# Rope sums moved from GpSimd to VectorE, and the low parts of a group divided by halves

## What was changed

VectorE's steps become 8 and 10 to 15 in groups 0 to 29 (before: 2, 4, 6, 8, 10, 12, and also 14 in groups 14 to 29); GpSimd makes the low parts of steps 0 to 7 and 9. The rope sums of groups 2 to 31, made beside groups 0 to 29, go to VectorE at the same steps, behind its scan. The eight sums ahead of the first group stay with GpSimd, and so do the low parts of the rotated queries and keys (steps 11 and 13). Groups 30 and 31 keep their division.

```diff
-DVE_STEPS = (2, 4, 6, 8, 10, 12)
+DVE_STEPS = (8, 10, 11, 12, 13, 14, 15)
...
-LATE_DVE_STEPS = {**{g: DVE_STEPS + (14,) for g in SENDING}, GROUPS - 2: (1, 3, 5, 7, 9, 11, 13, 15), GROUPS - 1: (0, 1, 2, 4, 5, 6, 8, 9, 10, 12, 13, 14, 15)}
+LATE_DVE_STEPS = {GROUPS - 2: (1, 3, 5, 7, 9, 11, 13, 15), GROUPS - 1: (0, 1, 2, 4, 5, 6, 8, 9, 10, 12, 13, 14, 15)}
...
+            def rope_add(n, j):
+                a, t = PROJ[j]
+                dve.wait_ge(swap_in[swap_slot(n, j)], swaps_in(n, j))
+                part = rotated(n, a, t)
+                dve.tensor_tensor(part, part, swap_to(n, j), ALU.subtract).then_inc(rope_sum, 1)
...
                     if g < LAST - 1 and s in PROJ_STEPS:
                         rotate(g + 2, PROJ_STEPS.index(s))
+                    if g < LAST - 1 and s in ROPE_STEPS:
+                        rope_add(g + 2, ROPE_STEPS.index(s))
...
                     if g < LAST - 1:
-                        if s in ROPE_STEPS:
-                            rope_add(g + 2, ROPE_STEPS.index(s))
                         for a in (1, 0):
```

## The program it belongs to

```python
c_q = h @ w_down_q.T
c_kv = h @ w_down_kv.T
q = (c_q @ w_up_q.T).reshape(b, s, H, DH).transpose(0, 2, 1, 3)
k = (c_kv @ w_up_k.T).reshape(b, s, H, DH).transpose(0, 2, 1, 3)
v = (c_kv @ w_up_v.T).reshape(b, s, H, DH).transpose(0, 2, 1, 3)
q = _apply_rope_subspace(q, DR)      # e*cos - o*sin, e*sin + o*cos on pairs of channels
k = _apply_rope_subspace(k, DR)
scores = jnp.einsum('bhqd,bhkd->bhqk', q, k) * scale
attn = jax.nn.softmax(scores, axis=-1)
out = jnp.einsum('bhqk,bhkd->bhqd', attn, v)
...
x = x + _layernorm(attention(_layernorm(x)))
x = x + _layernorm(experts(_layernorm(x)))
```

## Where the time went without the edit

| | |
|---|---|
| median of three runs | 1480.79 us |
| profiled execution | 1483.0 us, span 1481.0 us |
| TensorE (PE) busy | 1395.0 us, 94% |
| VectorE (DVE) busy | 1218.1 us, 82% |
| GpSimd (POOL) busy | 1131.5 us, 76% |
| ScalarE (ACT) busy | 1043.5 us, 70% |
| chain that ended last | PE 77%, DVE 10%, ACT 4%, issue 3%, POOL 3% |

### Its profile

The page is one execution under the profiler, slowest core; times in us unless marked ns, Lnnn a source line. Parts: engine busy times, 40 slices in busy tenths (PEclk is TensorE's granted clock), DMA queues, the critical chain, the costliest instruction groups (busy, mean ns, idle before and its releaser), DMA issues.

```text
span 1481.0 us, 45293 instructions
## 1 busy us (share of the span) xinstructions
PE 1395.0 (94%) x17868; PEld 927.9 (63%) x17868; DVE 1218.1 (82%) x2724; ACT 1043.5 (70%) x2034; POOL 1131.5 (76%) x651
## 2 busy tenths in 40 slices
PE   4899999999999999999999999998999999999994
PEld 1366666666666666666665656665666656689984
DVE  7788887888888888988888899888888898865576
ACT  2677777778877977778787867776778767644344
POOL 5588887988787777989787879897887879624375
PEclk8899999999999999999999999999999999999998
DMA  6445443643233333433233223232333335033222
GB/s 171 119 115 144 138 138 114 175 122 93 73 94 87 80 80 78 106 83 84 76 91 93 73 68 90 74 89 68 84 91 90 83 78 165 28 117 96 63 61 72
DMA packets 104081, 142.31 MB, mean 96 GB/s; under 512 B 16960, under 2 KB 51520, under 8 KB 103488
## 3 DMA queue, kind: packets, MB, share of 16 engines
q1 hardware_dynamic: 100800, 133.13, 33.6%
q0 software_dynamic: 3072, 6.30, 1.5%
HBM read 20.49 MB, written 24.38 MB: 30 GB/s over the span
## 4 chain that ended last, share of the span: by engine, by line
PE 77%; DVE 10%; ACT 4%; issue 3%; POOL 3%; DMA 1%; SPq 1%; DVEq 0%; ACTq 0%; POOLq 0%
PE psum L861 13%; PE psum L969 12%; PE psum L967 12%; PE psum L990 7%; PE psum L988 7%; PE psum L992 7%; PE psum L1071 5%; DVE probs_lo L1592 4%; PE psum L1100 3%; PE psum L845 3%; PE psum L887 3%; DVE scan_out L1556 2%; PE psum L878 2%; POOL probs_lo L2035 1%; ACT ahead L1241 1%
## 5 line engine op out<-in xcount | busy, mean ns | idle before, releaser
L1253 ACT ACTIVATE probs<-psum 128x512 f32<-128x512 f32 x1024 | 619.5, 608 | 239.8 <-PE psum L969 239.2
L2035 POOL TENSOR_TENSOR probs_lo<-probs 128x1024 f16<-128x1024 f32 x295 | 643.5, 2186 | 168.3 <-ACT probs L1253 164.2
L988 PE MATMUL psum<-cv,probs 128*128 128x66 f16 x4096 | 476.1, 193 | 4.1 <-DVE probs_lo L1592 2.6
L990 PE MATMUL psum<-cv,probs 128*128 128x64 f16 x4096 | 475.8, 194 | 0.0
L992 PE MATMUL psum<-cv,probs_lo 128*128 128x66 f16 x4096 | 474.5, 192 | 0.0
L1556 DVE CUSTOM_DVE_ANT_0 scan_out<-psum,ahead 128x512 f16<-128x512 f32 x512 | 346.9, 685 | 128.9 <-PE psum L861 115.1
L990 PEld LDWEIGHTS psum<-cv,probs 128*128 128x128 bf16 x4096 | 380.3, 97 | 110.3 <-issue 2.5
L988 PEld LDWEIGHTS psum<-cv,probs 128*128 128x128 bf16 x4096 | 385.5, 97 | 64.3 <-DVE probs_lo L1592 3.6
L967 PE MATMUL psum<-q_both,k_twice 128*128 128x512 f16 x1024 | 388.2, 379 | 3.3 <-ACT probs L1253 3.2
L969 PE MATMUL psum<-q_max,k_ones 65*128 65x512 f16 x1024 | 390.7, 382 | 0.0
L992 PEld LDWEIGHTS psum<-cv,probs_lo 128*128 128x128 f16 x4096 | 380.0, 98 | 0.0
(11 more groups left out here) (223 smaller groups left out, 1756.3 us busy)
## 6 DMA issues: line engine op xcount, KB each, us to landing
t_swapped<-t_sin SPq DMA_DIRECT2D x248, 128.0 KB, 2.1
k_twice<-qk_hi SPq DMA_DIRECT2D x128, 128.0 KB
slots<-oacc SPq DMA_DIRECT2D x25, 512.0 KB, 3.1
q_lone<-qk_hi SPq DMA_DIRECT2D x64, 128.0 KB, 2.4
q_both<-qk_hi SPq DMA_DIRECT2D x64, 128.0 KB
q_both<-qk_lo SPq DMA_DIRECT2D x64, 128.0 KB
q_max<-qk_hi SPq DMA_DIRECT2D x64, 128.0 KB
k_ones<-qk_lo SPq DMA_DIRECT2D x64, 128.0 KB
```

Of the source, the lines that this page charges most:

```text
L988: pe.matmul(acc, high[:, q * P:(q + 1) * P, 1], v[:, 0:VLO], start=opens, stop=False, skip_group_check=True)
L990: pe.matmul(acc[:, 0:DH], high[:, q * P:(q + 1) * P, 1], v[:, VLO:VW], start=False, stop=False, skip_group_check=True)
L1253: act.activation(probs[s % 4][:, i, :], score_ps[tile % SCORE_BANKS], ACT.Exp, scale=SCALE).then_inc(probs_done, 1)
L2035: pool.tensor_tensor(probs_lo[s % 4][:].rearrange("p a n -> p (a n)"), p, p.bitcast(BF16).rearrange("p (n two) -> p n two", two=2)[:, :, 1 ...
```

## A guess before measuring

TensorE was taken to bound the kernel from roughly 45 to 1250 us. VectorE's net 3 to 4.5 us per group would use up its spare 4.7 us, costing TensorE half a microsecond per group, about 15 us: 1496 us, between 1472 and 1525.

## On the chip

The edit cost 6.6% of the run time.

The changed kernel takes 1577.86 us (1571.7 to 1581.49, 8 runs) beside 1480.86 us for the kernel before: ratio 1.0657, 95% interval 1.0634 to 1.0679, so 97 us slower. Its profiled execution took 1575.08 us, with a span of 1573.1 us.

The account below looks back on a forecast made before the run.

Parts of the forecast that it names:

- VectorE gets 3 to 4.5 us more per group: VectorE, per attention group: four rope sums add 5.2 us, less 2 us of waiting; groups 0 to 13 add 1.2 us.
- The low parts lose 2 us of waiting per group: VectorE's seven low parts, second half of a group: GpSimd has little left there, so they wait 2 us less.
- This uses up the 4.7 us that were spare, and VectorE stands near 97%: VectorE in each 40 us group: the net addition takes its spare 4.7 us, leaving it level with TensorE.
- TensorE then loses half a microsecond per group, 15 us: TensorE in the 30 groups: VectorE's scans give banks back late in bursts, costing about 15 us in all.
- the bursts: VectorE: a rope sum behind GpSimd's low part, six low parts in a row, layer norm pieces; scans free banks late.
- The common port is used less, so lockouts vanish and the kernel may end at 1472 us: Port of VectorE and GpSimd: 120 sums cost it 0.6 instead of 1.27 us, scans run undelayed; chance of faster 0.22.
- The wait for GpSimd is the greater part of a rope sum: Rope sums on VectorE, steps 3 to 9: 0.7 us of waiting each beside about 0.6 us of own work.

## Afterwards

### Why the prediction failed

The forecast was 1496 us, 15 us slower, with an upper bound of 1525 us; measured were 1577.86 us, 97 us slower.

**The main cause.** Attention is done in 32 groups of 16 steps. VectorE works its list in order, and in every step its scan must free one of three PSUM banks before TensorE can go on, so VectorE may be late by about one step, whatever its average load is. The change makes it late in two stretches.

(1) From step 10 on VectorE has the low part of every step: 1.2 us beside a scan of 0.68 us, in steps that took 2.2 to 2.9 us in the mean before the change. The room that is left is enough where nothing else falls there: in groups 1 to 9, with the same seven low parts, step 1 became only 1.4 us longer in all. Where VectorE also has pieces of the layer norm or of the choice of experts for the batch before, they pile up until step 1 of the next group, 2 to 4 us in each of nine groups and 33 us over groups 10 to 29. With the 120 rope sums left out altogether, the kernel still took 1525 us, ratio 1.030: 46 us for the division by halves, of which step 1 has 34.5 us. With the low parts of steps 14 and 15 given back to GpSimd in the changed kernel, step 1 lost 5.5 instead of 35.3 us, but step 0 lost 19.8 us.

(2) The rope sums on VectorE bring the other 52 us (1577.9 less 1525.2, or 3.5 points), in steps 5 and 9 to 13. Again other work matters: of the 18 us that step 11 owes to the sums, 11 us lie in groups 0 to 4, where VectorE also makes the low part of a weight (2.3 us) around it. With the sums moved alone, and the low parts divided as before, the loss was 61 us (ratio 1.041), so 46 and 61 us add up to somewhat more than the 97 us of both.

Point by point:

- *VectorE gets 3 to 4.5 us more per group.* Its busy time grew by 149.6 us, 5.0 us in each of 30 groups. Near, and too low mainly by the wait for GpSimd: a sum took 1.73 us, where 1.3 us was put.
- *The low parts lose 2 us of waiting per group.* They went from 1671 to 1503 ns, which is 1.2 us over seven. Those of steps 12 to 14 take 1.21 us, as hoped, but those of steps 10 and 11 take 2.38 and 1.72 us, as GpSimd makes the low parts of the rotated queries and keys beside them. That of step 15, newly VectorE's, takes 1.21 us in 20 groups and 2.4 to 2.9 us in the ten where VectorE comes to it late and meets the first of GpSimd's new row.
- *This uses up the 4.7 us that were spare, and VectorE stands near 97%.* It did not: from 650 to 900 us VectorE was busy 228.3 of 250 us, 91%. Over the 30 groups it still had 109 us without work, 3.6 us per group, but little of it from step 10 on, where it was busy 96% of the time (86% before).
- *TensorE then loses half a microsecond per group, 15 us.* This is the step that failed. TensorE's groups became 3.0 us longer (90.3 us over 30). The prediction compared the spare time that VectorE has in a whole group, 4.7 us, with the added load, as if spare time in step 2 could be spent in step 12. It named the bursts (a sum behind a low part, six low parts in a row) but gave them no price of their own. The run without sums refutes the reckoning by load most clearly: VectorE was busy 1193.9 us there, less than the 1218.1 us of the kernel before, and the time rose by 3%.
- *The common port is used less, so lockouts vanish and the kernel may end at 1472 us*, the way to the other side. The lockouts of the key difference (one VectorE subtraction per group with both inputs in SBUF, 0.68 us when alone) did vanish (1.16 us in the mean before, 0.68 after, in groups 0 to 29). It gained nothing that can be seen beside the rest. With the low parts moved alone and the sums left with GpSimd, such a lockout reached 9.7 us for one key difference, and the ratio was 1.098, with 98 us lost in step 10, where TensorE waits for VectorE behind it.
- *The wait for GpSimd is the greater part of a rope sum* (0.7 of 1.3 us in the sum, 1.04 of 1.73 us by the trace if the work alone is 0.69 us as in the key difference). True of the duration; the cost did not follow it. With a sum cut to 8 of its 512 columns nearly all of the wait stayed (1.22 us for each, of which the work is 0.26 us at most) and the ratio fell to 1.037, 10 us above no sums at all. One reading is that a VectorE that comes earlier waits longer for the same end of a GpSimd operation, so that what delays the scans is its own half microsecond behind that end. It is not shown step by step, and no run kept the work without the wait; waiting may still use up room that the work then lacks.
- ScalarE, which takes the high parts of the sums in order and waited 74.5 us for them, was not in the prediction. With the high parts taken a step later that wait was gone, and the kernel gained 18 us, most of it in step 9 and at the group's start, so it is a way on which part of the sums' delay travels. The sums of 8 columns also brought this wait down, to 16.8 us, so their gain of 42 us is not all VectorE's own lateness.

Left open: why giving the low parts of steps 14 and 15 back to GpSimd gave only 1.0 point (1.056) though step 1 recovered; the delay reappeared in step 0 of some groups. How the 52 us of the sums divide between waiting, work and ScalarE's path is open too.

### What to carry to other kernels

When engines pass work through two or three buffers, reckon load per step and not per loop: for each step add up what the in-order engine has there, and compare it with the step of the bound engine. Reckon the rarest groups too, those that carry extra work, as most of the loss at the group's start was in nine of 30. Here a side task spread over every other step did better than one in a row with a lower total (1481 us with VectorE 1218 us busy, against 1525 us with 1194 us, the rope sums left out), so do not place the work of an engine that feeds the bound one all in one half of the loop. Before giving GpSimd a row of elementwise operations without gaps, look for the VectorE operation with inputs in SBUF that must get in between.

### What the runs showed of the hardware

- A VectorE operation whose inputs lie in SBUF can be kept out by several GpSimd instructions in a row: one of 0.69 us took 9.74 us while GpSimd ran five elementwise instructions without a gap.
- The wait is not only that of operations with two tensors: a `tensor_scalar` in place on f32 in SBUF, columns taken with a step of two, took from 0.52 to 3.29 us beside GpSimd (1.44 us in the mean), and an operation of 8 columns with two inputs took 1.22 us in the mean and 0.26 us at least.
- VectorE's scan, which reads one input from PSUM and one from SBUF, takes 682 to 686 ns in the mean in every one of these kernels, with GpSimd busy 56% to 76% of the span.
